# Cross-attention's last key on VectorE, preparation's loads at once, and output buffers of one batch

### What does this kernel compute?

```python
def xattn(hidden_q, kv_c, Wq, w_kc_q, w_kc_kv, W_qr, W_kr, Wo):   # hidden_q (32, 32, 512), kv_c (32, 257, 128)
    q_hk = (hidden_q @ Wq.T).reshape(b, s, H, K)                  # H = 16, K = 128
    q_big = einsum('bshk,hkq->bshq', q_hk, w_kc_q)                # q = 384
    kv_rope = kv_c * cos[None] + rotate_half(kv_c) * sin[None]    # 257 keys
    q_r = einsum('bshq,hqr->bhsr', q_big, W_qr)                   # r = 64
    k_r = einsum('bld,hdr->bhlr', kv_rope, W_kr)
    attn = softmax(einsum('bhsr,bhlr->bhsl', q_r, k_r), axis=-1)
    ctx_c = einsum('bhsl,bld->bhsd', attn, kv_rope)
    ctx_lat = einsum('bhsd,hkd->bshk', ctx_c, w_kc_kv)
    return ctx_lat.reshape(b, s, H * K) @ Wo.T

x = x + xattn(layernorm(x), ctx, ...)
x = x + attn(layernorm(x), ...)       # 16 query heads, 4 key heads, causal window; not touched by the change
x = x + moe(layernorm(x), ...)        # 8 experts, top 2; not touched
```

### Which lines change?

It touches three places.

Preparation: every group's weights get buffers of their own, so no load waits; W_qr arrives per group in longer rows (and the transposes of w_kc_q then take every third column); ScalarE, in place of VectorE, copies the transposed w_kc_q; the steps stand in another order; the keys and tables of the first batches are loaded here and GpSimd rotates the first four batches' keys here. The normalised rows and W_kr lie in the output tile's memory.

The 257th key: its transposes, copy, split and product are gone. GpSimd writes its scaled probabilities (128x4), which are stored to DRAM and read back as one row spread over all 128 partitions (128x512); VectorE adds probability times key to the product as it copies it out.

The output: six buffers of one batch each in place of one tile of four, each stored on its own (256 KB); the order of the elements in DRAM changes, and the projection's splits read it so.

```diff
+                wqr_d = A["W_qr"].rearrange("(g h) (q c) r -> g q h (c r)", h=HG, c=QC)
+
+                def load_group(g):
+                    sp.dma_start(kcq[:, g], kcq_d[g]).then_inc(kcq_in[g], 16)
+                    sp.dma_start(wqr[:, g * HG:(g + 1) * HG].rearrange("q h c r -> q h (c r)"), wqr_d[g]).then_inc(wqr_in[g], 16)
+                    sp.dma_start(wq[:, g], wq_d[g]).then_inc(wq_in[g], 16)
+
+                load_group(0)
                 sp.dma_start(x[:, 0:NT // 2], x_d[:, 0:NT // 2]).then_inc(x_in[0], 16)
-                sp.dma_start(wq[:, 0], wq_d[0]).then_inc(wq_in[0], 16)
-                sp.dma_start(kcq[:, 1], kcq_d[1]).then_inc(kcq_in[1], 16)
+                load_group(1)
                 sp.dma_start(x[:, NT // 2:], x_d[:, NT // 2:]).then_inc(x_in[1], 16)
-                sp.dma_start(wq[:, 1], wq_d[1]).then_inc(wq_in[1], 16)
+                load_group(2)
                 sp.dma_start(last[:, :], A["ctx"][:, L - 1, :]).then_inc(last_in, 16)
                 sp.dma_start(last_cos[:, :], A["last_cos"]).then_inc(last_in, 16)
                 sp.dma_start(last_sin[:, :], A["last_sin"]).then_inc(last_in, 16)
-                sp.dma_start(wkr[:, :, :], A["W_kr"].rearrange("h c r -> c h r")).then_inc(wkr_in, 16)
-                for g in range(2, NG):
-
-                    sp.wait_ge(ready, job["kcqT", g - 2, 2] + 1)
-                    sp.dma_start(kcq[:, g % 2], kcq_d[g]).then_inc(kcq_in[g % 2], 16)
-                    sp.wait_ge(ready, job["m1", g - 2, 1] + 1)
-                    sp.dma_start(wq[:, g % 2], wq_d[g]).then_inc(wq_in[g % 2], 16)
-
-                sp.wait_ge(last_cut, 2)
-                for part, rows in enumerate((last_hi, last_lo)):
-                    sp.dma_start(sh.last_dram[part], rows[:, :].bitcast(F32)).then_inc(last_out, 16)
-                sp.wait_ge(last_out, 32)
+                sp.dma_start(wkr, A["W_kr"].rearrange("h c r -> c h r")).then_inc(wkr_in, 16)
+                sh.load_tables(sp)
+                sh.load_keys(sp, 0, 0)
+                load_group(3)
+                sh.load_keys(sp, 0, 1)
+
+            @block.gpsimd
+            def _(pool):
+                pool.wait_ge(sh.table_in, 32)
+                for part in range(3):
+                    sh.rope(pool, 0, 0, part)
...
+        steps = keyless(0) + [("m2", 0), ("spread", 0)] + keyless(1) + [("root", 0), ("scale", 0)] + merged(0) + [("m2", 1)] + turns(0, 1)
+        steps += [("spread", 1)] + merged(1) + keyless(2) + [("root", 1)] + turns(2, 3) + [("scale", 1), ("m2", 2)] + turns(4, 5)
+        steps += keyless(3) + merged(2) + [("m2", 3)] + turns(6, 7) + [("krT", 0), ("krT", 1), ("lastT",)] + merged(3)
...
-                            mm = nc.tensor.transpose(bank[:, h * P:(h + 1) * P], kcq[:, g % 2, h, q * P:(q + 1) * P], sh.ident[:, :])
+                            mm = nc.tensor.transpose(bank[:, h * P:(h + 1) * P], kcq[:, g, h, q::QC], sh.ident[:, :])
...
+def rotary_keys(nc, A, sh, ctx):
...
+    def load_tables(sp):
+        sp.dma_start(cos[:, :, :], A["cos"]).then_inc(table_in, 16)
+        sp.dma_start(sin[:, :, :], A["sin"]).then_inc(table_in, 16)
+
+    def load_keys(sp, i, k):
+        for b in range(BT):
+            sp.dma_start(raw[:, k, b], kv_d[2 * i + k, :, b]).then_inc(raw_in[k], 16)
+
+    def rope(pool, i, k, part):
+        n = 2 * i + k
+        flat = rot[:, n % 2].rearrange("p b c d -> p b (c d)")
+        if part == 0:
+            pool.wait_ge(raw_in[k], 16 * BT * (i + 1))
+            cb = cos[:, :, :].rearrange("p c d -> p (c d)").unsqueeze(1).to_broadcast([P, BT, LC * DC])
+            nc.gpsimd.tensor_tensor(flat, raw[:, k].rearrange("p b c d -> p b (c d)"), cb, ALU.mult).then_inc(raw_free, 1)
+        elif part == 1:
+            for a in range(2):
+                to, of = slice(64 * a, 64 * a + 64), slice(64 - 64 * a, 128 - 64 * a)
+                sb_ = sin[:, :, to].unsqueeze(1).to_broadcast([P, BT, LC, 64])
+                nc.gpsimd.tensor_tensor(half[:, :, :, to], raw[:, k, :, :, of], sb_, ALU.mult).then_inc(raw_free, 1)
+        else:
+            pool.wait_ge(raw_free, 3 * n + 3)
...
+
+        steps = [("rope", 0, 0, 3)] + [("qr", 0, j) for j in range(SLOTS)] + keys(0, 0)
...
+                def store(n):
+                    i, b = divmod(n, GB)
+                    sp.wait_ge(free, job["av", i, b] + 1)
+                    sp.dma_start(sh.ctx_dram[n // BT, :, n % BT], out[n % OUTS]).then_inc(out_done[n % OUTS], 16)
+
+                def share_end(n):
+                    u = n % BUFS
+                    sp.wait_ge(end_done, n + 1)
+                    sp.dma_start(sh.end_dram[n], end[:, u]).then_inc(end_out[u], 16)
+                    if n >= BUFS:
+                        sp.wait_ge(free, job["av", *divmod(n - BUFS, GB)] + 1)
+                    sp.wait_ge(end_out[u], 16 * (n // BUFS + 1))
+                    row = sh.end_dram[n].rearrange("p g -> (p g)").unsqueeze(0).to_broadcast([P, 4 * P])
+                    sp.dma_start(end_all[:, u], row).then_inc(end_in[u], 16)
+
+                for n in range(B):
+                    i, b = divmod(n, GB)
+                    if n >= LAG:
+                        store(n - LAG)
+                    if b == 0 and i + 1 < SG:
                         load_keys(i + 1, 0)
                         load_keys(i + 1, 1)
-                    store_tile(i, 0)
-                    if i + 1 < SG:
-                        last_rows(i + 1, 0)
-                    store_tile(i, 1)
-                    if i + 1 < SG:
-                        last_rows(i + 1, 1)
+                    share_end(n)
+                for n in range(B - LAG, B):
+                    store(n)
...
-                        ends = spread[:, n % 2].rearrange("p (g x) -> p g x", g=4)[:, :, 0:TAIL:32]
-                        nc.gpsimd.tensor_tensor(ends, attn[:, at, :, L - 1:L].to_broadcast([P, 4, 3]),
-                                                recip[:, at].unsqueeze(2).to_broadcast([P, 4, 3]), ALU.mult).then_inc(norm_done, 1)
+                        if n >= BUFS:
+                            pool.wait_ge(end_out[n % BUFS], 16 * (n // BUFS))
+                        nc.gpsimd.tensor_tensor(end[:, n % BUFS].unsqueeze(2), attn[:, at, :, L - 1:L], recip[:, at].unsqueeze(2),
+                                                ALU.mult).then_inc(end_done, 1)
...
-                            dve.wait_ge(out_done, 16 * (2 * i + b // BT + 1))
-                        nc.vector.tensor_copy(out[:, :, (b % BT) * S:(b % BT + 1) * S],
-                                              bank[:, :].rearrange("p (h s) -> p h s", h=H)).then_inc(free, 1)
+                        n = nth(i, b)
+                        if n >= OUTS:
+                            dve.wait_ge(out_done[n % OUTS], 16 * (n // OUTS))
+                        dve.wait_ge(end_in[n % BUFS], 16 * (n // BUFS + 1))
+
+                        nc.vector.scalar_tensor_tensor(
+                            out[n % OUTS].rearrange("p (g h s) -> p g h s", g=4, h=4),
+                            end_all[:, n % BUFS].rearrange("p (h s g) -> p g h s", h=4, g=4), sh.lastT[:, n:n + 1],
+                            bank[:, :].rearrange("p (g h s) -> p g h s", g=4, h=4), ALU.mult, ALU.add).then_inc(free, 1)
 
...
-                        pe.wait_ge(free, job["aT", i, b, LC] + 1)
-                        nc.tensor.matmul(bank[:, :], last[0:TAIL, k, b % BT, :], aT_last[0:TAIL, :], start=True, stop=False)
                         for c in range(LC):
                             pe.wait_ge(free, job["aT", i, b, c] + 1)
                             mm = three_passes(nc, bank[:, :], kv_hi[:, k, b % BT, c], kv_lo[:, k, b % BT, c],
-                                              aT_hi[:, c], aT_lo[:, c], False, c == LC - 1)
+                                              aT_hi[:, c], aT_lo[:, c], c == 0, c == LC - 1)
...
-                sp.wait_ge(sh.ctx_stored, 16 * (NT + 1))
+                for u, stored in enumerate(sh.ctx_stored):
+                    sp.wait_ge(stored, 16 * len(range(u, B, len(sh.ctx_stored))))
                 with sp.Fori(0, NT // 2) as i:
                     for k in range(2):
                         sp.wait_ge(c_lo_done, 2 * i + k + 1)
-                        sp.dma_start(raw[:, k].rearrange("p h t -> p (h t)"), sh.ctx_dram[2 * i + k]).then_inc(raw_in[k], 16)
+                        sp.dma_start(raw[:, k].rearrange("p h t -> p (h t)"), sh.ctx_dram[2 * i + k].rearrange("p b x -> p (b x)")).then_inc(raw_in[k], 16)
...
+        sh.ctx_stored = [ctx.enter_context(nc.semaphore(f"ctx_stored{u}")) for u in range(6)]
```

More of the change, by code:

```diff
@@ L133, in prepare, with bounds @@
     NG = H // HG
+    def bounds(half):
+        return half * NT // 2, (half + 1) * NT // 2
     with ExitStack() as ctx:
@@ L156, in prepare, with keyless, turns, merged @@
         ring = [ctx.enter_context(nc.psum_tensor(f"p_ring{n}", [P, BANK], F32)) for n in range(NB)]
```

(104 more changed lines are left out.)

132 lines of the change are left out of this document (48 added, 84 removed).

### What does the profiler show before the change?

The page is one execution under the profiler, slowest core; times in us unless marked ns, Lnnn a source line. Parts: engine busy times, 40 slices in busy tenths (PEclk is TensorE's granted clock), DMA queues, the critical chain, the costliest instruction groups (busy, mean ns, idle before and its releaser), DMA issues. The chain is left out here.

```text
span 1165.6 us, 15972 instructions
## 1 busy us (share of the span) xinstructions
PE 1051.4 (90%) x5907; PEld 880.1 (76%) x5908; DVE 621.4 (53%) x1067; ACT 396.4 (34%) x753; POOL 337.6 (29%) x258
## 2 busy tenths in 40 slices
PE   6889999999589996999999998737999999999996
PEld 6878888887458875878777786736888888888884
DVE  3627777777473325264655646462255554566261
ACT  0227666666341103021111211312154343445240
POOL 0048666664210000000000000324234553556251
PEclk9879999999989995999999999657999999999998
DMA  9320020200473204011111000764046563576200
GB/s 289 112 66 19 39 74 38 75 37 38 140 269 129 74 0 151 13 37 46 37 46 37 1 1 1 266 220 135 30 142 210 186 232 94 205 240 209 100 27 18
DMA packets 67844, 119.00 MB, mean 102 GB/s; under 512 B 13128, under 2 KB 24168, under 8 KB 65745
## 3 DMA queue, kind: packets, MB, share of 16 engines
q1 hardware_dynamic: 61872, 103.61, 26.3%
q0 software_dynamic: 4880, 12.59, 3.4%
q10 hardware_dynamic: 1040, 2.10, 0.5%
HBM read 103.83 MB, written 17.86 MB: 104 GB/s over the span
## 5 line engine op out<-in xcount | busy, mean ns | idle before, releaser
L64 PE MATMUL f_up<-f_w_hi,f_xT_lo 128*128 128x512 f32 x320 | 130.1, 407 | 1.4 <-DVE f_xT_lo L59 1.4
L66 PE MATMUL f_up<-f_w_hi,f_xT_hi 128*128 128x512 f32 x320 | 126.4, 395 | 0.0
L65 PE MATMUL f_up<-f_w_lo,f_xT_hi 128*128 128x512 f32 x320 | 126.2, 394 | 0.0
L1197 POOL TENSOR_TENSOR f_w_lo<-f_raw,f_w_hi 128x2048 fp32r<-128x2048 f32 x19 | 101.6, 5366 | 57.8 <-ACT f_w_hi L1295 57.8
L1295 ACT CAST f_w_hi<-f_raw 128x2048 fp32r<-128x2048 f32 x48 | 91.8, 1916 | 35.4 <-PE f_up L66 18.4
L1197 DVE TENSOR_TENSOR f_w_lo<-f_raw,f_w_hi 128x1024 fp32r<-128x1024 f32 (+1 forms) x57 | 99.8, 1781 | 3.1 <-issue 2.0
L920 POOL COPY s_v<-s_v_all 128x1024 f32<-128x1024 f32 x4 | 4.2, 1042 | 321.6 <-PE s_ring L66 321.6
L59 DVE TENSOR_TENSOR f_hT_lo<-f_hT,f_hT_hi 128x512 fp32r<-128x512 f32 x40 | 27.7, 692 | 89.7 <-ACT f_hT_hi L1309 89.7
L560 ACT ACTIVATE x_attn<-x_score,x_negmax 128x257 f32<-128x257 f32 x128 | 59.0, 474 | 42.8 <-DVE x_negmax L589 42.8
L64 PEld LDWEIGHTS f_up<-f_w_hi,f_xT_lo 128*128 128x128 f32 x320 | 61.2, 191 | 13.4 <-DVE f_xT_lo L59 1.8
L66 PEld LDWEIGHTS f_up<-f_w_hi,f_xT_hi 128*128 128x128 f32 x320 | 60.9, 190 | 13.4
(11 more groups left out here) (288 smaller groups left out, 2616.4 us busy)
## 6 DMA issues: line engine op xcount, KB each, us to landing
f_raw<-in_w SPq DMA_DIRECT2D x32, 1024.0 KB, 5.1
f_raw<-in_ffn_wo SPq DMA_DIRECT2D x16, 1024.0 KB, 7.3
ctx_out<-ctx_tile SPq DMA_DIRECT2D x8, 1024.0 KB, 4.1
o_raw<-ctx_out SPq DMA_DIRECT2D x8, 1024.0 KB, 4.9
p_wq<-in_Wq SPq DMA_DIRECT2D x4, 1024.0 KB, 7.8
x_raw<-in_ctx SPq DMA_DIRECT2D x32, 128.0 KB, 2.6
o_wo<-in_Wo SPq DMA_DIRECT2D x4, 1024.0 KB, 9.9
s_wq<-in_wq SPq DMA_DIRECT2D x4, 1024.0 KB, 5.6
```

The source lines that it names most:

```text
L64: nc.tensor.matmul(out, lhs_lo, rhs_hi, start=first, stop=False)
L65: nc.tensor.matmul(out, lhs_hi, rhs_lo, start=False, stop=False)
L66: return nc.tensor.matmul(out, lhs_hi, rhs_hi, start=False, stop=last)
L1197: return engine.tensor_tensor(w_lo[:, p, at], raw[:, p, at], w_hi[:, p, at].bitcast(F32), ALU.subtract)
```

### How fast was the old version?

| | before |
|---|---|
| median of 3 runs (lowest to highest) | 1164.26 us (1163.58 to 1168.89) |
| profiled execution, its span | 1167.38 us, 1165.6 us |
| TensorE busy, share of the span | 1051.4 us, 90% |
| VectorE, ScalarE, GpSimd busy | 621.4, 396.4, 337.6 us |
| first product of cross-attention starts at | 68.13 us |
| window 262 to 291 us (last group): TensorE, VectorE, ScalarE, GpSimd busy | 26.24, 22.64, 19.82, 12.66 us of 29.00 |
| one split of a 128x512 probability tile on VectorE (x_aT_lo), one copy by ScalarE (x_aT_hi) | 686 ns, 597 ns |
| split of the 257th key's 4x512 (x_aT_last), its copy by ScalarE | 684 ns, 585 ns |
| maximum of 128x257 on VectorE; copy of the 128x512 output | 415 ns; 683 ns |
| exponential of 128x257 on ScalarE, and the read of its sum | 474 ns, 203 ns |
| store of 1 MB of output, issue to landing; load of 128 KB of keys | 4.1 us; 2.6 us |
| granted clock of TensorE, windows 29 to 58, 58 to 87, 87 to 116 us | 0.88, 0.71, 1.00 |

### Did it help?

Change in run time: -2.8%.

The changed kernel takes 1133.72 us (median of 4, 1127.18 to 1136.73) against 1166.37 us before (median of 4): a ratio of 0.9716 with a 95% interval of 0.9678 to 0.9753. That is 32.65 us less; the forecast was 1125 us in a range of 1109 to 1142. The profiled executions took 1136.73 us (span 1135.0) after and 1167.38 us (span 1165.6) before.

The account below looks back on a forecast made before the run. TensorE was taken to bound cross-attention. Savings of 23.5 us (first three groups), 2 (last group), 11 (preparation) and 2 (projection's wait for Wo) sum to 38.5 us off 1164.26: about 1125 us, range 1109 to 1142.

Parts of the forecast that it names:

- TensorE did bound cross-attention: Cross-attention, middle group: TensorE busy for 55.77 of 59.00 us, VectorE for 43.43, GpSimd for 37.37.
- The term for that work: Cross-attention's first three groups: 257th key's transposes (0.44 us) and product (0.54 us) leave TensorE, 23.5 us for 24 batches.
- VectorE does not take over: First three groups: VectorE loses a 684 ns split a batch, ScalarE a 585 ns copy, so neither becomes the bound.
- 2 us of gain there: Cross-attention's last group: only 2 us counted of a possible 8, because of SyncE's stores, landing wait and read back.
- 4 to 5 us a batch for SyncE's two transfers: Last group: small store, landing and read back per batch, estimated from the 2.6 us of a 128 KB load.
- 8 us there: Last group of cross-attention: the possible gain, of which the forecast counted only 2 us.
- The mechanism: Last group: SyncE must, every batch, issue a store and the small store, wait for its landing, then issue the read back.
- three kinds of wait: Preparation: most of 4.2 us for W_qr, 2.7 us for first rotated keys, smaller merging-step waits; 11 us together.
- the clock: Preparation: the stretch runs partly at a lower granted clock (0.88, then 0.71), which can give or take some 6 us.
- the early rotation of the first keys: Preparation: rotating the first keys early takes away the 2.7 us wait for them.
- The smallest term: Projection's start: the 10.0 us wait for Wo behind a 1 MB store shrinks by 2 us with 256 KB ahead.
- 25.5 us forecast for cross-attention's groups: Cross-attention: 23.5 us for the first three groups and 2 us for the last.

### Why was the prediction right, and which of its terms were off?

**The outcome has two causes of about equal size.** The kernel went from 1166.37 to 1133.72 us, a ratio of 0.9716. With the new preparation alone, and the 257th key and the output left as before, it took 1149.95 us, 16.9 us less than before (13 to 20 us by its interval). The remaining 16.2 us are what the 257th key's path and the output buffers bring together.

**TensorE did bound cross-attention, as forecast.** The first three groups of eight batches went from 173.2 and 173.3 us to 155.9 and 155.8 in the two traces of each kernel. In one of them TensorE's busy time went from 54.59 us of 57.80 (148.9 to 206.7 us before) to 48.88 us of 52.50.

**The term for that work was near, but it was counted without what comes back.** The forecast took 0.98 us a batch, 23.5 us for 24 batches. With the key left out altogether (no transfers, a plain copy by VectorE) the three groups took 151.6 us, 21.7 us less: 0.90 us a batch. Of that, 3.4 us come back because VectorE's multiply-and-add takes 1.14 us where the copy took 0.68, and 0.8 us with the read back, which leaves 17.4 us. The forecast said that VectorE does not take over, since it loses a split of 684 ns. That holds for busy time (40.67 us of 52.50), but TensorE stands once per group at the transposes of the probabilities that follow those of the keys, for a query split and then for a bank that this longer operation frees (3.1 us and 0.9 us in all). With the copy neither wait shows; shorter ones for the probabilities' split stand in their place (3.6 us in nine).

**In the last group the sign was wrong.** The forecast counted 2 us of gain there, with 4 to 5 us a batch for SyncE's two transfers. In fact the group went from 45.3 to 47.4 us in one trace and from 45.4 to 49.9 us in the other. With no transfers it took 39.9 us, 5.4 us less than before (the forecast had 8 us there). So the way through DRAM costs 7.5 to 10 us in these eight batches. A batch could take 4.10 us there, and SyncE's loop takes 5.52: it issues a read back, the output store and the small store within 0.84 us and waits 4.68 us from issue of the small store to issue of its read back; VectorE then waits 1.4 to 2.2 us for the read back in four batches (in the second trace 2.1 to 3.1 us in six). The mechanism was named in the forecast; the size of the loop was put too low by about 1 us, and it was set beside the old batch of about 4.8 us, where the batch that it has to fit is the new one of 4.1 us.

The Trainium skill, page "DMA: Bandwidth & Descriptors", section "Rules for kernel authors", advises to issue a transfer early and wait on its semaphore late, so that its fixed cost overlaps with computation. The first three groups agree, where two batches of some 5 us cover the two transfers and removing them gave 0.8 us; the last group does not leave that time.

**Preparation was the term most undervalued.** The forecast took 11 us from three kinds of wait and left the clock as something to give or take 6 us. The two stretches up to the first score product gave 15.9 us on average of two traces each, and the run with the new preparation alone 16.9 us. From the first product to the first score product 4.3 us fall away in every trace (23.0 to 18.7 us). The forecast put 2.7 us of that down to the early rotation of the first keys; it is their early load, since with the rotation put back to the start of cross-attention the stretch took 18.7 us and the kernel 1132.8 us. The rest, 7 to 17 us between single traces, is less waiting and a faster pace: six traces with the new preparation start cross-attention between 52.6 and 60.8 us, two with the old one at 68.1 and 69.7.

In the first trace of each kernel less waiting accounts for it: TensorE's waits behind its first load fell from 8.9 to 1.3 us and the start by 7.3, which with the 4.3 us is close to the forecast's 11. In the second traces these waits fell only from 8.2 to 6.4 us and the start by 16.0, so that most of it is pace: TensorE's four merging steps took 15.3 us against 23.6 (in the first traces 21.3 against 23.2). The forecast had left this pace out of the sum, and no run shows what makes it rise early. Part of it is given back where TensorE runs ahead of others: it waited 2.9 us for weights in one trace, and 6.2 us for normalised rows in another, where VectorE's steps of 0.16 us took 1.2 us and more while GpSimd rotated the keys.

The Trainium skill, page "SBUF — State Buffer", section "Who interferes with whom", says that GpSimd and certain VectorE instructions, those with two SBUF inputs among them, contend for one shared pair of ports, which is an exclusive lock. The traces agree: a 128x4 product on VectorE took 0.16 us without the rotation beside it and 1.65 us with it, and ended with the rotation's first pass.

**The smallest term brought nothing.** The forecast gave 2 us for the wait for Wo behind a shorter store. The gap from cross-attention's last product to the projection's first went from 10.0 and 8.5 us to 9.3 and 9.6 us.

So the total (38.5 us forecast, 32.65 measured) was right within its range partly by luck, because errors of both signs met: 25.5 us forecast for cross-attention's groups where the traces show 14 (17.4 less 3.3), 2 us for the projection's start where they show none, 11 us for preparation where they show 16. The remaining 2.7 us lie in the stages behind, where the only edit is the order in which the projection's splits read the output. That order does not explain them: with the new preparation alone, which keeps the old order, these stages took 841.3 us, where the two traces of the changed kernel have 842.9 and 841.1 and those of the kernel before 845.9 and 843.5. The cause stays open.

### What carries over to other kernels?

A detour through DRAM that hides behind a long batch shows as soon as the batch gets short: compare the loop of the issuing queue (issue, landing, issue), not one transfer's time, with the shortest batch of the stage. Work taken from the bounding engine is worth its start-to-start time, less what the replacing operation adds to the engine that frees the next bank. A stretch in which an engine starts slow varies by several microseconds between executions of one kernel, so take two traces before a saving there is put down to an edit; and work moved there for an idle engine can hold up a busy one.

### What did the runs show of the hardware that was not expected?

- The column of the granted clock reads 1.00 from 20 to 30 us of the changed kernel's first trace, where 32 products of 64 columns took 6.93 us (17.72 to 24.65 us), and also 1.00 from 42 to 61 us, where the same 32 took 3.68 us. At the start of the program the lower pace is read from the length of the products, not from that column.
- VectorE's multiply-and-add of 128x512 takes 746 ns in the expert stage, with its operands in order, and 1145 ns here, where it reads the weights with three elements skipped after each. That the order is the cause was not tried.
- GpSimd's rotation of keys (three passes, 33 to 40 us) stretches VectorE's small steps beside it from 0.16 us to 1.2 to 2.3 us, and the normalisation of two tiles from 1.00 to 3.94 us.
- A store of 2 KB, 16 bytes from each partition, takes 3.2 us to land in the median over the kernel, and 4.6 us in the last group, where a read back and an output store of 256 KB each were issued within 0.84 us ahead of it. The output store alone does not make it: in six batches of the first and third groups it stands 0.4 us ahead too, the read back 2.4 to 4.6 us, and SyncE goes on after 2.2 to 2.9 us. Neither was taken away alone.
